# A small rank-stacked vector spread over partition quadrants by 0/1 matmuls and one ScalarE copy, with the order of the stages shifted

## The diff under test

The 16 quadrant copies of a lot go. In their place `spread` runs eight bf16 matmuls (for each sequence one with `to_pair` and one with `to_three`, matrices of zeros and ones), which put the terms of all four sequences in the first PSUM bank of `up_ps`, and `keep_v` on ScalarE evicts that bank (128x512) into one `v_terms` tile. On TensorE `spread` stands behind the first mix of a lot step, and each `up` moves behind the first quarter of the next mix, the last one of a lot ahead of the next `down`. On VectorE each register load moves from a group of four at the head of the lot step to just ahead of its own `pick_a`, and each pick stands right behind a `finish`. On the load side the mixing matrices of the first four sequences, the condition and the adapter numbers are loaded from ScalarE's queue instead of SyncE's; SyncE issues x first. The order of the prologue's turns and mixes changes, GpSimd clears the two new matrices and ScalarE sets their ones. (GpSimd's w selections of a lot also run ahead of its b selections; that part of the diff, new semaphores and the last lines of VectorE are cut here.)

```diff
@@ -81,7 +81,10 @@
         v_two = sb("v_two", [P, D], BF16)
         v_pair = sb("v_pair", [P, D], BF16)
         v_three = sb("v_three", [P, D], BF16)
-        v_terms = [sb(f"v_terms{t}", [P, D], BF16) for t in range(LOT)]
+
+        v_terms = sb("v_terms", [P, LOT, D], BF16)
+        to_pair = sb("to_pair", [P, LOT, LOT, Q], BF16)
+        to_three = sb("to_three", [P, LOT, LOT, Q], BF16)
         y_ps = [ctx.enter_context(nc.psum_tensor(f"y_ps{i}", [P, BANK], F32)) for i in range(Y_BANKS)]
         up_ps = ctx.enter_context(nc.psum_tensor("up_ps", [P, CHUNKS * D], F32))
...
@@ -158,19 +159,12 @@
                 sp.wait_ge(z_done, b + 1)
                 sp.dma_start(out[b, :, :], y_sb[s]).then_inc(z_stored[s], 16)
-            sp.dma_start(cond_sb[:, :], condition).then_inc(cond_loaded, 16)
             sp.dma_start(x_sb[0][:, :EARLY], x[0, :, :EARLY]).then_inc(x_loaded[0], 16)
-            sp.dma_start(adapter_sb[:, :], adapter).then_inc(adapter_loaded, 16)
-            sp.wait_ge(cond_loaded, 16)
-            load_w(0)
             sp.dma_start(x_sb[0][:, EARLY:], x[0, :, EARLY:]).then_inc(x_rest_loaded, 16)
+            load(1, 1)
             load_a(0)
-            load_w(1)
-            load(1, 1)
+            load(2, 2)
             load_a(1)
-            load_w(2)
-            load(2, 2)
-            load_w(3)
             load(3, 3)
             sp.dma_start(b_all[:, :], down_b.rearrange("p a k r -> p (a k r)")).then_inc(b_loaded, 16)
             sp.dma_start(w_all[:, :], mix_w.rearrange("c s d -> c (s d)")).then_inc(w_loaded, 16)
...
@@ -232,6 +235,8 @@
             diagonal(ident)
             diagonal(ident_bf)
             pool.wait_ge(built, 4)
+            nc.gpsimd.memset(to_pair[:, :, :, :], 0.0).then_inc(rows_cleared, 1)
+            nc.gpsimd.memset(to_three[:, :, :, :], 0.0).then_inc(rows_cleared, 1)
             first_w(0)
             first_w(1)
             first_w(2)
...
@@ -282,18 +286,32 @@
             def up_chunk(t, c):
                 return nc.tensor.matmul(up_ps[:, c * D:(c + 1) * D], a_sel[t % 2][:, c * P:(c + 1) * P],
-                                        v_terms[t][:, :], start=True, stop=True)
-
-            def up(b, t):
-                pe.wait_ge(v_ready, b + 1)
+                                        v_terms[:, t, :], start=True, stop=True)
+
+            def spread(lot):
+                pe.wait_ge(v_step, STEPS * (lot + 1))
+                wait(pe, rows_set, 2)
+                wait(pe, z_done, lot * LOT)
+                for t in range(LOT):
+                    place = up_ps[:, t * D:(t + 1) * D]
+                    nc.tensor.matmul(place, to_pair[:, t, :, :].rearrange("p a r -> p (a r)"), v_pair[:, :],
+                                     start=True, stop=False)
+                    last = nc.tensor.matmul(place, to_three[:, t, :, :].rearrange("p a r -> p (a r)"),
+                                            v_three[:, :], start=False, stop=True)
+                last.then_inc(v_spread, 1)
+
+            def up(lot, t):
+                b = lot * LOT + t
+                pe.wait_ge(v_ready, lot + 1)
                 pe.wait_ge(a_ready, b + 1)
                 wait(pe, z_done, b)
                 for c in range(CHUNKS):
                     last = up_chunk(t, c)
                 last.then_inc(up_made, 1)
-            def up_by_bank(b, t):
-                pe.wait_ge(v_ready, b + 1)
+            def up_by_bank(lot, t):
+                b = lot * LOT + t
+                pe.wait_ge(v_ready, lot + 1)
                 pe.wait_ge(a_ready, b + 1)
                 pe.wait_ge(z_done, banks_before(b))
                 for q in range(QUARTERS):
@@ -315,16 +333,23 @@
                         a_terms[:, a * CHUNKS + c, :, :].rearrange("p j r -> p (j r)"), ident_bf[:, :])
                 last.then_inc(turned, 1)
-            def lot_step(lot, half, landed):
+            def lot_step(lot, half, landed, first=False):
+
                 before = half * LOT
                 for t in range(LOT):
                     b = lot * LOT + t
-                    for q in range(QUARTERS):
-                        mix(b, before + t, q, landed)
-                        if t == 0 and q == 0:
-                            down(lot - 1, 1 - half)
-                    up(b - LOT, t)
+                    mix(b, before + t, 0, landed)
+                    if t > 0:
+                        up(lot - 1, t - 1)
+                    else:
+                        if not first:
+                            up(lot - 2, LOT - 1)
+                        down(lot - 1, 1 - half)
+                    for q in range(1, QUARTERS):
+                        mix(b, before + t, q)
+                    if t == 0:
+                        spread(lot - 1)
             pe.wait_ge(warm_set, 1)
             for _ in range(WARM):
@@ -335,29 +360,25 @@
                     if (b, q) == (0, EARLY // BANK):
                         pe.wait_ge(x_rest_loaded, 16)
                     mix(b, b, q, 16)
-            turn(0)
-            turn(1)
             for q in range(QUARTERS):
                 mix(2, 2, q, 16)
-            turn(2)
-            turn(3)
-            mix(3, 3, 0, 16)
-            mix(3, 3, 1)
-            turn(4)
-            turn(5)
-            mix(3, 3, 2)
-            mix(3, 3, 3)
-            turn(6)
-            turn(7)
+            for a in range(4):
+                turn(a)
+            for q in range(QUARTERS):
+                mix(3, 3, q, 16)
+            for a in range(4, ADAPTERS):
+                turn(a)
             pe.wait_ge(stacked_dve, ADAPTERS)
             pe.wait_ge(stacked_act, ADAPTERS)
-            lot_step(1, 1, 32)
+            lot_step(1, 1, 32, True)
             with pe.Fori(1, BODIES) as i:
                 for half in range(2):
                     lot_step(i * 2 + half, half, i * 32 + half * 16 + 16)
+            up(LOTS - 2, LOT - 1)
             down(LOTS - 1, 1)
+            spread(LOTS - 1)
             for t in range(LOT):
-                up_by_bank(WHOLE + t, t)
+                up_by_bank(LOTS - 1, t)
         @block.scalar
         def _(act):
@@ -368,6 +389,24 @@
                 nc.scalar.copy(y_sb[k][:, q * BANK:(q + 1) * BANK],
                                y_ps[bank_of[k * QUARTERS + q]][:, :]).then_inc(y_kept, 1)
+            def keep_v(lot):
+                act.wait_ge(v_spread, lot + 1)
+                nc.scalar.copy(v_terms[:, :, :].rearrange("p t d -> p (t d)"), up_ps[:, 0:LOT * D]
+                               ).then_inc(v_ready, 1)
+
+            def lot_step(lot, half, stored=0):
+                b, k = lot * LOT, half * LOT
+                for t in range(LOT):
+                    for q in range(QUARTERS):
+                        keep(b + t, k + t, q, stored)
+                    if t == 0:
+                        keep_v(lot - 1)
+
+            def load_w(b):
+                which = act.value_load(cond_sb[0:1, b:b + 1], min_val=0, max_val=S - 1)
+                act.dma_start(w_first[b][:, :], mix_w[:, bass.ds(which, 1), :].rearrange("c s d -> c (s d)")
+                              ).then_inc(w_first_loaded[b], 16)
+
             def repeat_term(i, term):
                 terms = a_terms[:, part_of(i), :, :]
                 act.wait_ge(first_term if term == 1 else second_term, i + 1)
@@ -379,40 +418,45 @@
                 act.wait_ge(turned, a + 1)
                 nc.scalar.copy(a_stack[:, a, T // 2:T], stack_ps[a % 2][:, T // 2:T]).then_inc(stacked_act, 1)
+            act.dma_start(cond_sb[:, :], condition).then_inc(cond_loaded, 16)
+            act.dma_start(adapter_sb[:, :], adapter).then_inc(adapter_loaded, 16)
             act.wait_ge(warm_set, 1)
             nc.scalar.copy(act_first[:, :], warm[:, 0:1])
-            keep(0, 0, 0)
-            keep(0, 0, 1)
+            act.wait_ge(cond_loaded, 16)
+            for b in range(LOT):
+                load_w(b)
+            act.wait_ge(rows_cleared, 2)
+            ones = ident_bf[:, :].rearrange("p (t r) -> p t r", r=Q)
+            for quad in range(LOT - 1):
+                last = nc.scalar.copy(to_pair[:, :, quad, :], ones)
+            last.then_inc(rows_set, 1)
+            nc.scalar.copy(to_three[:, :, LOT - 1, :], ones).then_inc(rows_set, 1)
+            for q in range(QUARTERS):
+                keep(0, 0, q)
             repeat_term(0, 1)
-            keep(0, 0, 2)
-            keep(0, 0, 3)
+            keep(1, 1, 0)
+            keep(1, 1, 1)
             repeat_term(0, 2)
+            keep(1, 1, 2)
+            keep(1, 1, 3)
+            keep(2, 2, 0)
+            keep(2, 2, 1)
+            repeat_term(1, 1)
+            keep(2, 2, 2)
+            keep(2, 2, 3)
+            repeat_term(1, 2)
+            for a in range(4):
+                stack(a)
             for q in range(QUARTERS):
-                keep(1, 1, q)
-            repeat_term(1, 1)
-            repeat_term(1, 2)
-            stack(0)
-            stack(1)
-            for q in range(QUARTERS):
```

(95 more changed lines are left out.)

## The computation

```python
def _L0_cond_ref(x, condition, weights):          # weights (16, 128, 128)
    W = weights[condition]
    return jnp.einsum('bct,bcd->bdt', x, W)
def _L1_cond_ref(x, A, B, adapter_ids):           # A (8, 2048, 16), B (8, 16, 2048)
    B_sel = B[adapter_ids]
    A_sel = A[adapter_ids]
    Bx = jnp.einsum('bni,bri->bnr', x, B_sel)
    out = jnp.einsum('bnr,bor->bno', Bx, A_sel)
    return out * SCALING                          # 1.0
x = x + _L0_cond_ref(x, itok_B_0_15, L0_cond_weights)
x = x + _L1_cond_ref(x, L1_cond_A, L1_cond_B, itok_B_3_7)
```

## Where the time went without the edit

| | |
|---|---|
| time, median of 3 | 413.1 us (412.89 to 413.33) |
| profiled execution | 413.84 us, span 412.1 us, granted TensorE clock 0.976 |
| busy, share of the span | PE 372.4 us (90%), DVE 285.6 (69%), ACT 162.6 (39%), POOL 91.7 (22%) |
| DMA | 137.87 MB, mean 335 GB/s, packets 87.2% of 16 engines' span |
| one `mix` quarter's ACT copy (256) | 586 ns |
| `finish` (60) | 137.3 us, 2288 ns each |
| quadrant copies, v_pair (192) and v_three (64) | 47.2 and 13.2 us |
| `pick_a` copies (64) | 44.6 us |

### Profiler output for the unedited kernel

The page is one execution under the profiler, slowest core; times in us unless marked ns, Lnnn a source line. Parts: engine busy times, 40 slices in busy tenths (PEclk is TensorE's granted clock), DMA queues, the critical chain, the costliest instruction groups (busy, mean ns, idle before and its releaser), DMA issues.

```text
span 412.1 us, 13780 instructions
## 1 busy us (share of the span) xinstructions
PE 372.4 (90%) x5259; PEld 357.7 (87%) x5259; DVE 285.6 (69%) x497; ACT 162.6 (39%) x270; POOL 91.7 (22%) x205
## 2 busy tenths in 40 slices
PE   8698997999989999999989999999989999999923
PEld 5598997898989898998989998998979998999923
DVE  2733947767594957768495967769495966769695
ACT  3574442434244342534335342434334342434300
POOL 2540303113030313113040313113040313203000
PEclk9899999999999999999999999999999999999975
DMA  6993598898989999898989989898989989896558
GB/s 229 419 392 110 185 350 336 288 415 328 384 336 363 388 324 394 299 418 322 371 351 362 403 311 397 308 401 330 369 342 363 411 316 398 282 408 265 229 205 281
DMA packets 21477, 137.87 MB, mean 335 GB/s; under 512 B 2388, under 2 KB 2900, under 8 KB 5460
## 3 DMA queue, kind: packets, MB, share of 16 engines
q1 hardware_dynamic: 21460, 137.64, 87.2%
HBM read 70.52 MB, written 67.11 MB: 334 GB/s over the span
## 4 chain that ended last, share of the span: by engine, by line
DVE 33%; PE 32%; DVEq 16%; issue 13%; DMA 2%; POOL 1%; SPq 1%
PE y_ps L265 18%; DVEq L455 16%; DVE v_terms L451 14%; DVE y_all L462 9%; PE up_ps L284 8%; PE v_ps L277 4%; DVE a_sel L458 3%; DVE y_all L468 2%; DMA w_first<-in_mix_w 2%; PE up_ps L313 2%; DVE v_pair L440 1%; DVE v_three L445 1%; DVE v_one L437 1%; DVE v_two L443 1%; POOL y_all L226 0%
## 5 line engine op out<-in xcount | busy, mean ns | idle before, releaser
L265 PE MATMUL y_ps<-w_sel,x_sb 128*128 128x128 f32 x2048 | 248.7, 279 | 3.6 <-issue 2.5
L265 PEld LDWEIGHTS y_ps<-w_sel,x_sb 128*128 128x128 f32 x2048 | 236.8, 193 | 7.6 <-issue 6.3
L368 ACT COPY y_all<-y_ps 128x512 f32<-128x512 f32 x256 | 150.0, 586 | 223.0 <-PE y_ps L265 223.0
L462 DVE TENSOR_TENSOR y_all<-y_all,up_ps 128x2048 f32<-128x2048 f32 x60 | 137.3, 2288 | 89.8 <-issue 51.8
L284 PE MATMUL up_ps<-v_terms,a_sel 128*128 128x128 bf16 x1024 | 70.1, 223 | 25.5 <-DVE y_all L462 10.9
L215 POOL COPY b_sel<-b_all 128x256 f32 x128 | 54.4, 454 | 168.6 <-PE v_ps L277 150.1
L284 PEld LDWEIGHTS up_ps<-v_terms,a_sel 128*128 128x128 bf16 x1024 | 62.3, 100 | 31.1 <-issue 27.6
L277 PE MATMUL v_ps<-y_all,b_sel 128*32 128x128 f32 x2048 | 59.6, 273 | 2.5 <-issue 2.5
L277 PEld LDWEIGHTS v_ps<-y_all,b_sel 128*32 128x32 f32 x2048 | 55.0, 110 | 4.7 <-issue 2.8
L200 POOL TENSOR_TENSOR w_sel<-w_all,ident 128x128 f32<-128x128 f32 x60 | 27.6, 460 | 106.2 <-PE y_ps L265 100.9
L451 DVE COPY v_terms<-v_pair 32x128 bf16<-32x128 bf16 x192 | 47.2, 246 | 3.8
(11 more groups left out here) (26 smaller groups left out, 42.3 us busy)
## 6 DMA issues: line engine op xcount, KB each, us to landing
x_sb<-in_x SPq DMA_DIRECT2D x63, 1024.0 KB, 8.2
out_z<-y_all SPq DMA_DIRECT2D x60, 1024.0 KB, 7.0
out_z<-y_all SPq DMA_DIRECT2D x16, 256.0 KB, 2.9
a_all<-in_up_a SPq DMA_DIRECT2D x2, 512.0 KB, 6.1
b_all<-in_down_b SPq DMA_DIRECT2D x1, 1024.0 KB, 12.2
w_all<-in_mix_w SPq DMA_DIRECT2D x1, 1024.0 KB, 15.1
x_sb<-in_x SPq DMA_DIRECT2D x1, 768.0 KB, 4.1
w_first<-in_mix_w SPq DMA_DIRECT2D x4, 64.0 KB, 5.9
```

The costliest lines, as they stand in the source:

```text
L265: last = nc.tensor.matmul(y_ps[bank_of[n]][:, j * D:(j + 1) * D], x_sb[k % X_SLOTS][:, c * P:(c + 1) * P], w_sel[k % 2][:, :], start=True, ...
L368: nc.scalar.copy(y_sb[k][:, q * BANK:(q + 1) * BANK], y_ps[bank_of[k * QUARTERS + q]][:, :]).then_inc(y_kept, 1)
L462: nc.vector.tensor_tensor(y_sb[k], y_sb[k], up_ps[:, :], ALU.add).then_inc(z_done, 1)
```

## Expected

The prediction took TensorE to bound the kernel at 22.35 us a lot; 413.1 less 14.5 for the lots, less 3 for the prologue, plus 1.5 for waits on loads gave 397 us, range 391 to 404.

## On the chip

Faster: a run takes 2.9% less time than it did.

The changed kernel takes 401.19 us, median of four runs (399.47 to 403.67), against 413.22 for the kernel before: ratio 0.971, 95% interval 0.965 to 0.977. The profiled execution took 399.47 us, with a span of 397.4.

A forecast was written before the change was run, and what follows sets the result against it.

The forecast's parts named there:

- TensorE sets the pace, at 22.35 us a lot: In the lots: VectorE needs some 14 us a lot, so TensorE bounds it at 22.35 us, 1.0 less.
- 14.5 were summed: In the lots: the shorter lot saves 14.5 us over 15 lot steps.
- 21.7: In a lot: TensorE's own work, four mixes with their ups at 18.08 us plus down at about 3.65.
- 0.45 and 0.2 were summed: Added to TensorE a lot: eight bf16 matmuls about 0.45 us, and some 0.2 us of ScalarE's copy left uncovered.
- VectorE is in time because the copies come off it: VectorE in the lots: 3.3 us of copies go and a 2.29 us finish covers each register load, leaving some 14 us.
- 0.93 us of waiting for the copies and 0.56 for a finish: In a lot: TensorE's waits on VectorE, 0.93 us for quadrant copies and 0.56 for a late finish, within 1.6 us.
- priced the copies at 3.3 us: VectorE in the lots: the change takes 3.3 us of quadrant copies a lot off it.
- The prologue saves 3 us: Prologue: the third mixing matrix comes earlier and the extra matrices are set on ScalarE, 3 us saved.
- The 4.52 us that it counted by: Prologue: the third mixing matrix was taken to be 4.52 us late.
- Zero at the tail: Tail: an earlier first finish gains what exposed register loads cost, zero in sum.
- 1.5 us for waits on loads: Load side: 375 GB/s needed against a mean of 335, so 1.5 us is added back.
- 16 were forecast: Whole kernel: 14.5 us from the lots and 3 from the prologue saved, 1.5 taken back for waits on loads.

## Afterwards

### Why the prediction was right about the gain, and what it got wrong

**The main cause.** The kernel got faster because TensorE stopped waiting for VectorE in the lots: a lot went from 23.32 to 22.44 us. What ended the waits is the order of the stages; the matmuls that replace the copies were not needed for it. With the 16 quadrant copies put back and all else left changed, the kernel took 394.0 us (ratio to before 0.951, interval 0.945 to 0.957) with a lot of 21.87 us, and in its lots TensorE has no marked wait for VectorE. The kernel before with only the register loads and picks moved and the ups placed behind a quarter of the next mix took 392.1 us (0.951, 0.948 to 0.954).

**TensorE sets the pace, at 22.35 us a lot: right.** 22.44 us were measured. The stretch of the lots gave 14.8 us where 14.5 were summed, but by luck: 2.2 us of it are one idle stretch of TensorE inside a `down` that happened to be shorter in the second trace (0.3 us instead of 2.5, cause open), and the lots gave 12.6. The method was to price a lot by the spacing of rows in which TensorE does not wait (4.52 us for a mix and an `up`, 3.65 for `down`) and to call the rest of 23.32 waits. TensorE's own work was 21.9 us rather than 21.7 (21.87 a lot with the copies put back, where it waits for nothing marked). The matmuls and their eviction together cost 0.57 us a lot (22.44 less 21.87) where 0.45 and 0.2 were summed: the eight matmuls hold TensorE 0.45, as priced, and the mix quarter between them and the first `up` takes 0.1 longer.

**VectorE is in time because the copies come off it: the step that was wrong about the cause.** The forecast lumped the copies and the register loads into one lateness and let the change cure both. It read 0.93 us of waiting for the copies and 0.56 for a finish from one lot. The list of waits before (us in total, times, longest us) has them otherwise:

```profile
PE up_ps L284 <- DVE y_all L462: 10.9, 15, 0.9
...
PE up_ps L284 <- DVE v_terms L451: 7.8, 7, 2.4
```

TensorE waited for a finish in all 15 lots, and for the copies in six only, 5.4 us in all (the seventh wait, of 2.4, stands behind the last `down`). The forecast also priced the copies at 3.3 us a lot, where the table of the kernel before gives 3.8 (47.2 and 13.2 us over 16 lots). Loads and copies are links of one chain: loads, last finish, picks, split, copies, first finish, second `up`. With the register loads and picks moved alone the kernel took 409.5 us (lot 22.93): the wait for the copies was gone, and the second `up` waited 0.93 us instead, because the first finish stood behind the copies. With the ups moved too, the copies fit into the time that the extra quarter gives (392.1 us); with GpSimd's w selections put ahead of its b selections instead, they run faster and nearly fit (397.1 us). With all changed but the register loads put back into a block the kernel took 406.4 us; in every second lot the block delayed the last finish by 2.0 to 2.8 us, which explains some 3 us of the difference. So the order was worth the gain, and the matmuls ask 6 to 7 us of it back (401.2 against 394.0 timed, 397.4 against 391.3 by span).

**The prologue saves 3 us: wrong in sign.** The forecast looked at the third mixing matrix, which came late, and took earlier issue for earlier landing of all. The 4.52 us that it counted by were GpSimd's idle time; what TensorE waited for GpSimd behind it was 1.65 us, ahead of the first turn at 19.83 us. The first lot step began at 37.4 us instead of 35.6. The first mixing matrix, issued from ScalarE at 3.0 us while SyncE had put x and A under way, landed at 10.3 us, where it had landed at 5.7; TensorE stood 5.1 us and ran the next 3.7 at a granted clock of 0.50. With these loads put back on SyncE in the old order, and all else left changed, the matrix landed at 5.7, the lot step began at 33.95 and the kernel took 397.8 us. So the move of the loads lost 3.4 us by this pair of traces; in two more traces with the loads moved the first lot step began at 36.9 and 38.4 us. Whether the new order of mixes and turns gains anything by itself stays open: with the old prologue whole the first lot step began between 34.1 and 35.9 us in four traces. The clock alone does not order these: the second mix ran at a granted clock of about 0.7 both where the lot step began at 34.2 and where it began at 35.6.

**Zero at the tail, and 1.5 us for waits on loads: both too dark.** The tail shrank by 1.6 us: the first finish by bank starts 7.0 us behind the start of the last `down` instead of 8.5, as no copies stand ahead of it. No wait of TensorE on x appears in the lots, at 374 GB/s instead of 359. With the 0.3 us of the steady stretch these made up for 3.4 of the prologue's 4.8 us, so the sum lay near by luck, through misses that cancel: 14.7 us of the span gone in the profiled execution where 16 were forecast. The median of the timed runs, 401.2, fell by 12.0 us.

**What stays open.** The changed kernel's four runs spread over 4.2 us and the one profiled is the fastest; with the prologue's loads back they spread over 0.9 us. That could be the late first matrix, but with the same late loads and the copies put back the four runs spread over 1.6 us only, and no second profile of the changed kernel shows more. The matmuls alone in the kernel before, and the order of the ups without moving the loads, were not tried; nor were the copies with every order changed and the old prologue.

### What to carry to other kernels

When an engine waits at several points of a loop for one other engine, lay out that engine's chain and ask of each link how long the waiting engine can do without it; taking one link away can merely move the wait to the next, and putting the consumer one tile later can be worth more than making the link faster, at no cost. Work that is off the path is free, so moving it to the engine that sets the pace costs its full time. Small loads that the first instruction needs go ahead of the large ones; what counts is when they land, not when they are issued.

### What the runs showed of the hardware that was not expected

- GpSimd's copies beside them slow VectorE's small bf16 copies (32x128). The 192 copies from v_pair take 246 ns each in the kernel before and 253 with only the loads moved, where GpSimd copies its b tiles in the same microseconds; they take 200 ns in both kernels with these copies in which GpSimd does its w selections first. Over a run, with the 64 of v_three, that is 60.4 us against 50.4. The Trainium skill's page "SBUF — State Buffer", section "Who interferes with whom", says that a VectorE copy in a two-port mode and a GpSimd instruction lock each other out of a shared pair of ports; the trace agrees as far as the slowing goes, but no run here shows the mode of these copies.
- A register load from memory on VectorE's sequencer took 1.2 us in the median in the kernel before and 1.0 in the changed one, and it runs under an instruction that is already under way (in the changed kernel a load from 214.35 to 215.67 us under a finish from 214.25 to 216.53): four of them in a row ahead of a finish left VectorE idle for 3.5 to 4.5 us, and one behind each finish left none in the lots.
- A 64 KB load issued on ScalarE's queue 3.0 us into the run, with loads of x and A already on SyncE's, took 7.3 us to land; on SyncE's queue, ahead of all but the first piece of x, it took 2.7.
- After 5.1 us without work TensorE's granted clock was 0.50 (1.2 GHz) for the next 3.7 us, then 0.97 and 1.00. In the kernel with the prologue's loads back it was 1.00 through the whole prologue, an idle gap of 2.4 us included; in the kernel before, behind a gap of the same length, it was 0.69 from 12.7 to 18.2 us. With the loads and picks moved alone, where the prologue is the one before, it was 1.00 behind that gap and 0.71 from 18.2 to 24.0 us, behind a second gap of 2.0. The same gap thus cost clock in one execution and none in another.
- One core held 374 GB/s over 247 us of the changed kernel's lots and 376 over 264 us with the ups and picks moved, without TensorE waiting for x. The Trainium skill's page "HBM Reference", section "Specifications (TRN2)", gives 358 GB/s as a core's share and says that a core streaming alone goes well above it; the trace agrees that a core alone can go above the share, here by 4 to 5%.
